# Attention sums: six additions on the GpSimd engine and one column sum a head instead of three and three

## What was changed

All six blocks of j = 1, 2 and 3 are now added by POOL to the blocks of j = 0, so PE makes the sum over keys once, from j = 0. A later addition into the same block waits for the one before it. The values of j = 1, 2 and 3 stand together in unit 6 (before: units 2, 4 and 6), and the one sum stands in unit 10 behind the values of j = 0 of the next head (before: sums in units 6, 7 and 8).

```diff
-ADDS = T - 1
-SUMS = T - 1
+ADDS = UNITS2 - T
...
-                to = prob_0[:, h.n % 2, unit_pass2(v)[1]]
+                j, i = unit_pass2(v)
+                if j > 1:
+                    pool.wait_ge(S["added"], h.g * ADDS + [unit_pass2(w) for w in range(T, UNITS2)].index((j - 1, i)) + 1)
+                to = prob_0[:, h.n % 2, i]
                 nc.gpsimd.tensor_tensor(to, to, prob_j[:, v - T], ALU.add).then_inc(S["added"], 1)
...
                             if v < T:
-                                wait(act, S["sums"], (h.g - 1) * SUMS)
+                                wait(act, S["sums"], h.g - 1)
                             else:
                                 wait(act, S["values"], (h.g - 1) * T + unit_pass2(v)[0] + 1)
-                                if v < T + ADDS:
-                                    wait(act, S["added"], (h.g - 1) * ADDS + v - T + 1)
-                                else:
-                                    wait(act, S["sums"], (h.g - 1) * SUMS + T - unit_pass2(v)[0])
+                                wait(act, S["added"], (h.g - 1) * ADDS + v - T + 1)
...
-            def sums(h, j):
-                if j == T - 1 and h.n == 0:
+            def sums(h):
+                if h.n == 0:
                     wait(pe, S["SG"], h.bt.num)
-                if j == 0:
-                    pe.wait_ge(S["added"], (h.g + 1) * ADDS)
+                pe.wait_ge(S["added"], (h.g + 1) * ADDS)
                 for e in range(NE):
-                    ins = nc.tensor.matmul(b_sum[D * e:D * e + D, P * j:N].rearrange("p (i q) -> p i q", q=P),
-                                           k["ones_n"][:, h.n], prob_of(h, j, e),
-                                           start=(h.n == 0 and j == T - 1), stop=False, skip_group_check=True)
+                    ins = nc.tensor.matmul(b_sum[D * e:D * e + D].rearrange("p (i q) -> p i q", q=P),
+                                           k["ones_n"][:, h.n], prob_of(h, 0, e),
+                                           start=(h.n == 0), stop=False, skip_group_check=True)
                 ins.then_inc(S["sums"], 1)
...
                 if ending.real():
-                    if u in (2, 4, 6):
-                        values(ending, u // 2)
-                    if u in (6, 7, 8):
-                        sums(ending, (3, 2, 0)[u - 6])
+                    if u == 6:
+                        for j in range(1, T):
+                            values(ending, j)
                 if u == 10 and begun.real():
                     values(begun, 0)
+                if u == 10 and ending.real():
+                    sums(ending)
```

## What the kernel has to compute

```python
q = jnp.einsum('bsnd,neod->bneso', sx, wq)
scores = jnp.einsum('bnesd,bntd->bnest', q, k) * d ** 0.5 + causal
att = jax.nn.softmax(scores, axis=-1)
qkv = jnp.einsum('bnest,bntd->bnesd', att, v)
...
mixed = jnp.einsum('bnsed,bnse->bnsd', out.reshape(b, nh, s, ne, d), gs)
hn = layernorm(mixed + resid, ln_g, ln_b)
```

## Where the time went without the edit

| what | before |
|---|---|
| time, median of 3 runs | 1397.75 us (1394.0 to 1402.49) |
| the profiled execution's own time | 1401.32 us |
| its span | 1399.5 us |
| PE busy | 1183.4 us, 85% |
| DVE busy | 1059.5 us, 76% |
| POOL busy | 731.4 us, 52% |
| ACT busy | 661.2 us, 47% |
| PE in the chain that ended last | 50% |
| DMA in that chain | 10% |
| DVE in that chain | 8% |

### One profiled run, no edit

How to read it: one execution, slowest core, us unless ns; L and a number is a source line. 1 busy time by engine, 2 the same in 40 slices (tenths; PEclk the granted TensorE clock), 3 DMA queues, 4 the chain that set the end, 5 groups by cost and what they waited for, 6 DMA issues and landing times.

```text
span 1399.5 us, 22422 instructions
## 1 busy us (share of the span) xinstructions
PE 1183.4 (85%) x7590; PEld 620.3 (44%) x7590; DVE 1059.5 (76%) x2713; ACT 661.2 (47%) x1265; POOL 731.4 (52%) x643
## 2 busy tenths in 40 slices
PE   2767666753998999999999999999999999999952
PEld 2444434421444444444445454454545454444421
DVE  5788998842676877878787788878787787878732
ACT  2666665630444544545454554545454454545421
POOL 3566666550223554546556555654655454655753
PEclk9988888875799999999999999999999999999975
DMA  4322222006665637364655646455563736465000
GB/s 135 113 76 76 76 75 68 1 15 90 92 93 76 85 62 106 63 85 73 92 88 79 99 70 85 72 80 87 91 84 63 107 62 85 70 94 76 10 8 7
DMA packets 76833, 103.94 MB, mean 74 GB/s; under 512 B 8496, under 2 KB 35536, under 8 KB 76720
## 3 DMA queue, kind: packets, MB, share of 16 engines
q1 hardware_dynamic: 76720, 102.51, 44.1%
HBM read 21.36 MB, written 4.19 MB: 18 GB/s over the span
## 4 chain that ended last, share of the span: by engine, by line
PE 50%; DMA 10%; DVE 8%; issue 4%; ACT 2%; POOL 2%; SPq 2%; ACTq 0%; POOLq 0%; DVEq 0%
PE b_p L1167 12%; PE b_out L1204 8%; PE b_sum L1217 7%; PE b_p L1184 7%; DMA QS<-q 5%; DMA QS<-mrow 4%; PE b_tail L1301 3%; PE b_p L1187 3%; PE b_tail L1155 2%; PE b_p L1172 2%; DVE b_p L880 1%; DVE fx L966 1%; DVE minus_max L894 1%; PE b_tail L1275 1%; PE b_tail L1278 1%
## 5 line engine op out<-in xcount | busy, mean ns | idle before, releaser
L880 DVE CUSTOM_DVE_ANT_0 b_p<-b_p,causal 128x512 f32<-128x512 f32 (+1 forms) x512 | 317.3, 633 | 99.6 <-PE b_p L1167 98.0
L830 POOL TENSOR_TENSOR s_prob<-s_prob,s_prob_j 128x512 f32<-128x512 f32 x192 | 255.1, 1350 | 262.4 <-PE b_out L1204 257.0
L1167 PE MATMUL b_p<-KS,QS 96*128 96x512 f32 (+3 forms) x1024 | 339.3, 389 | 15.5 <-DVE s_row_max L880 8.6
L1145 ACT ACTIVATE s_prob_j<-b_p 128x512 f32<-128x512 f32 x384 | 223.3, 596 | 191.5 <-PE b_p L1184 136.8
L1184 PE MATMUL b_p<-QS,KS 98*128 98x512 f32 x640 | 284.9, 446 | 11.6 <-DMA QS<-mrow 10.7
L1167 PEld LDWEIGHTS b_p<-KS,QS 96*128 96x128 f32 x1024 | 176.7, 195 | 243.6 <-DVE s_row_max L880 100.3
L1145 ACT ACTIVATE s_prob<-b_p 128x512 f32<-128x512 f32 x256 | 152.7, 597 | 243.2 <-PE b_p L1184 169.9
L885 DVE TENSOR_REDUCE s_row_max<-b_p 128x2 f32<-128x512 f32 (+1 forms) x192 | 132.4, 690 | 67.7 <-PE b_p L1172 66.9
L1184 PEld LDWEIGHTS b_p<-QS,KS 98*128 98x128 f32 x640 | 127.0, 199 | 28.0 <-issue 14.8
L544 PE MATMUL b_hp<-probT,hs 128*128 128x512 f32 x128 | 75.9, 702 | 65.4 <-DVE probT L350 65.4
L1204 PE MATMUL b_out<-s_prob_j,V 128*32 128x384 f32 (+2 forms) x1536 | 124.6, 397 | 4.1 <-ACT s_prob_j L1145 4.0
(11 more groups left out here) (161 smaller groups left out, 1995.3 us busy)
## 6 DMA issues: line engine op xcount, KB each, us to landing
QS<-q SPq DMA_DIRECT2D x192, 256.0 KB, 6.1
adj<-in_adj SPq DMA_DIRECT2D x16, 1024.0 KB, 5.4
KS<-s SPq DMA_DIRECT2D x48, 256.0 KB, 5.6
live<-live SPq DMA_DIRECT2D x64, 128.0 KB, 9.4
x_all<-in_x SPq DMA_DIRECT2D x16, 256.0 KB, 5.7
sxT<-sxT_all SPq DMA_DIRECT2D x16, 256.0 KB, 5.8
out<-fo SPq DMA_DIRECT2D x16, 256.0 KB, 5.8
QS<-mrow SPq DMA_DIRECT2D x64, 16.0 KB
```

Of the source, the lines that this page charges most:

```text
L830: nc.gpsimd.tensor_tensor(to, to, prob_j[:, v - T], ALU.add).then_inc(S["added"], 1)
L880: nc.vector.tensor_tensor_reduce(out=src, in0=src, in1=k["causal"][:, N - width:N], scale=1.0, scalar=-3e38, op0=ALU.add, op1=ALU.max, acc ...
L1145: nc.scalar.activation(prob(h, v).rearrange("p e q -> p (e q)"), b_p2[:, v % 2], ACT.Exp, scale=SCALE).then_inc(S["p2_exp"], 1)
L1167: ins = nc.tensor.matmul(bank[:, i], QS[0:KROWS, h.n, e, P * tile:P * tile + P], KS[0:KROWS, h.bt.par, h.n, 0:width], start=(i == 0), stop ...
```

## Timing with the edit

The kernel now needs 7.0% more time.

The changed kernel takes 1496.69 us (median of 4 runs, 1495.24 to 1497.39) against 1399.58 us before (median of 4 runs, 1394.0 to 1402.49): 97 us more, a ratio of 1.0698 with a 95% interval of 1.0661 to 1.0735. It was forecast at 1384 us.

What follows compares the result with a forecast made beforehand. PE was taken to bound the stage; of 70 us saved there, losses in step 3 and partial gains in steps 0 and 2 left some 14 us: 1384 us, 8 times in 10 between 1345 and 1412.

Steps and rivals of the forecast that it cites:

- step 3: Last step of a batch: additions between POOL's mixes make the last mix about 3 us later; net loss about 2 us.
- the first term: PE without the sums of j = 2 and 3: 1.1 us a head saved, 70 us over 64 heads.
- the row maxima's transfer: Steps 0 and 2: PE comes sooner to the block needing row maxima from DMA, keeping only part of the gain.
- the second term: Three more POOL additions, 4.1 us a head: room over a batch (241 of 300 us), none in step 3.
- a gain of 1 us: Net of all four steps, about 1 us a batch over 16 batches: some 14 of the 70 us.

## Looking back

### Why the prediction was wrong

**The main cause.** The three more additions a head on POOL cost 88 of the 97 us: with them narrowed to 4 of 128 queries, every order and wait kept, the kernel took 1408.7 us instead of 1496.7; put into the kernel before, at full width and with all matmuls kept, they made it 1496.9 us. That the second figure is the changed kernel's own is in part chance: there the sum itself waits for the additions, 1.7 us a batch, as it doesn't in the changed kernel. About 72 of the 88 us are POOL's time in its fixed order: two powers that take as long as an addition (1.30 us), but hardly touch SBUF, in place of each narrowed addition brought the kernel from 1408.7 to 1481.2 us. On the other side nothing came in: with the additions narrowed, the 70 us of matmuls taken off PE shortened the kernel by nothing (1408.7 us against 1401.6 us before, run beside it).

**Right: POOL has no room in step 3, and its lateness there is passed on.** In step n = 3, the last of the four steps of a batch, POOL also makes the four mixes, the weighed sums of the experts' outputs. The prediction had the last of them come 3 us late and DVE wait for it. In the changed kernel it ended 16.2 us after the step's first addition, before 12.0: 4.2 us later. DVE's waits for mixes came to 2.1 us for the last and 1.1 us for the second a batch, and narrowing the additions in that step alone brought back 49 us, 3.1 us a batch. The mechanism holds; that the price is so close to 3 us is partly luck, for it is made of two waits and not of the last mix's lateness alone.

**Wrong, the first term: the saving on PE.** The prediction took 1.1 us a head as saved, kept it whole in step 1 and for the most part in steps 0 and 2, because PE was busy 289.79 of 300 us. The work did go away, but the kernel's time didn't. The windows of the kernel before and of the one with narrow additions, 450 to 1300 us (columns: us, then busy time of PE, PEld, DVE, ACT, POOL, then PE's clock, DMA share, GB/s):

```profile
450.00:1300.00 850.00, 823.71 (x5798) 416.89 (x5794) 693.00 (x1748) 419.80 (x794) 473.46 (x419) 0.98 0.55 81
```

```profile
450.00:1300.00 850.00, 765.11 (x4927) 422.47 (x4927) 677.92 (x1748) 410.70 (x793) 511.08 (x585) 0.96 0.55 81
```

Both stretches hold 55 heads (1,320 matmuls of the values of j = 1 to 3 at 24 a head, in each). PE's busy time fell from 823.71 / 55 = 14.98 to 13.91 us a head, and its idle time rose from 0.48 to 1.54 us. All that was saved became waiting. Most of it is waiting for DVE (kernel with narrow additions, 450 to 1300 us: microseconds in total, times, longest):

```profile
PE b_p L1167 <- DVE s_row_max L883: 22.2, 56, 0.7
PE b_out L1204 <- DVE OT L1011: 14.1, 13, 1.2
PE b_tail L1288 <- ACT fxT L1129: 13.0, 13, 1.5
PE b_tail L1300 <- DVE wo L952: 11.2, 26, 0.6
PE b_p L1184 <- DMA QS<-mrow: 8.6, 10, 1.1
PE b_p L1167 <- DVE s_row_max L888: 7.5, 27, 0.3
```

The four lines that name DVE are 55.0 us; before, PE's waits for DVE in that stretch were 5.6 us. The waits that hang on transfers, the third and fifth line, are 21.6 us, before 12.4; the row maxima's transfer, which the prediction named, is 8.6 of them, before 5.7. The chain that ended last shows what DVE and ACT were late for (same kernel, one batch in order of time: start, us, what):

```profile
784.29 11.45 DMA QS<-q
795.91 0.40 issue
796.32 0.78 ACT fxT L1129
797.14 1.79 PE b_tail L1288 x8
...
821.61 0.69 POOL half_sum L804
822.37 0.47 POOL mixed L809
822.91 0.47 POOL mixed L811
823.40 0.70 DVE sum_a L961
```

The transfer of a coming head's queries sets the time in step 2, and the mixes, with DVE behind them, in step 3, with hardly any extra additions. So PE was the busiest engine, but the batch was already set about as tightly by a loop through DMA and by one through POOL and DVE. That is read from the waits and the chain; no run shortened a transfer or a mix to show it.

**Wrong, the second term: additions only in step 3.** The prediction charged the other steps nothing for the additions, since POOL has room over a batch (241 of 300 us). With the additions narrowed in step 3 alone, the kernel took 1447.4 us; narrowed in all steps, 1408.7. The other steps cost 39 us, 2.4 us a batch. One such place is step 1, where POOL makes an addition for the feed-forward net, h (timeline, kernel after):

```profile
813.88 3.75 POOL L832 TENSOR_TENSOR s_prob<-s_prob,s_prob_j 128x512 f32<-128x512 f32 x3 [0.79 <-ACT s_prob_j L1144]
...
817.59 1.26 POOL L851 TENSOR_TENSOR h<-h,fxT 128x512 f32<-128x512 f32 x1
...
818.91 0.66 PE L1154 MATMUL b_tail<-ident,h 128*128 128x128 f32 x4 [1.49 <-POOL h L851]
```

The addition for h stands behind four additions instead of three, and PE, which transposes h next, stands still for 1.49 us; with all extra additions narrowed that wait was 6.3 us in 14 batches, 0.45 us each. So it is about 1 of the 2.4 us; where the rest falls is not worked out. Room over the batch says nothing on what stands behind an instruction in its order.

**The sum.** A batch: forecast a gain of 1 us. Measured: the additions cost 88 / 16 = 5.5 us where about 3 were charged, and the sums brought 0 of 4.4 us where all but a small part was kept; with narrow additions the kernel is 0.4 us a batch slower than before.

**What the grouping did.** Little: with the values back in their three units the changed kernel took 1487.2 us, 9.5 us less. With the extra additions narrowed it was the other way round: with the values back in their units and the sum in unit 8 the kernel took 1434.4 us, in the new grouping 1408.7.

### What to carry to other kernels

A busy share of 97% makes an engine the first to look at, not the only bound: before work is taken off it, look for the loops through other engines and DMA that take about as long, since the saving can stop at the nearest of them. Work moved to an engine with room on average is charged by its order: list what stands behind the new instructions in each step and who waits for it. And taking work from TensorE can cost time: without the sums, in the old order and with narrow additions, the kernel was slower than with them, at a lower granted clock (0.90 against 0.97).

### What the runs showed of the hardware that was not expected

**Less work on TensorE, and a longer time.** Two kernels have the extra additions narrowed to 4 of 128 queries and PE's work in the old order, and differ in the sums of j = 2 and 3 on PE: without them the kernel took 1434.4 us, with them 1406.5 us, and the intervals of the two ratios to the kernel before (1.0130 to 1.0271, 1.0021 to 1.0079) lie apart. The granted clock over 850 us was 0.90 without and 0.97 with them, over the whole span 0.869 to 0.888 in the three shorter runs without and 0.901 to 0.913 in the seven with. Time and clock go together within one execution too: in the profile without the sums the four batches from 455 us took 63.0 us each at a clock of 0.95, the eight from 707 us 67.5 us each at 0.86. One place where the clock fell, in five-microsecond windows (changed kernel with narrow additions; columns as above):

```profile
790.00:795.00 5.00, 5.00 (x29) 2.54 (x25) 3.36 (x10) 2.78 (x6) 5.00 (x4) 1.00 1.06 138
795.00:800.00 5.00, 3.46 (x14) 2.56 (x13) 2.70 (x12) 1.97 (x4) 4.25 (x6) 0.73 0.71 126
800.00:805.00 5.00, 5.00 (x36) 2.89 (x36) 1.13 (x8) 1.00 (x2) 1.05 (x1) 0.59 0.76 92
805.00:810.00 5.00, 3.78 (x32) 2.48 (x34) 4.81 (x13) 2.72 (x6) 0.00 (x0) 1.00 0.00 2
```

PE had stood still for 1.54 us up to 797.14, waiting for ACT behind the query transfer. In windows of one microsecond the granted clock was 1.00 up to 797 us, 0.50, which is 1.2 GHz, from 798 to 804 us, with PE busy all the time, and 1.00 again from 805 us. Idle time did not always bring it down: from 805 to 810 us PE was idle for 1.22 us in all, and the clock was 1.00. At the lower clock the block of values took 2.79 us (at 800.27), against 1.50 us for the same 24 matmuls at the full clock (at 817.94). The Trainium skill, in "TensorE: Matmul & The Clock Gate", section "Part 1: The HAM clock gate (the "warmup" mystery)", says that the clock is either 1.2 or 2.4 GHz and that the lower is what an idle engine gets; the trace shows the same two levels, with 2.79 against 1.50 us, the lower one behind the idle time and into the work that followed. In the changed kernel the clock takes its part too: 49.5 heads in 850 us (1,188 matmuls of the values) with PE busy for 734.26 us are 14.83 us a head, where 13.91 would do by the run with narrow additions. That the clock is the whole reason why the run without the sums is slower is argued from these rows; no run held the clock fixed.

**An addition on GpSimd holds VectorE's small instructions on SBUF.** The variance's last step on DVE, 128x16, took 174 ns in the mean before and 1,111 ns after (450 to 1300 us in both). One of them (timeline, kernel after):

```profile
799.98 1.27 POOL L832 TENSOR_TENSOR s_prob<-s_prob,s_prob_j 128x512 f32<-128x512 f32 x1 [1.78 <-ACT s_prob_j L1144]
800.17 1.11 DVE L974 TENSOR_SCALAR var_a<-var_a 128x16 f32<-128x16 f32 x1
```

It starts in the addition and ends, at 801.28, with it (801.25). With two powers in place of each extra addition it isn't held (timeline of that run):

```profile
795.93 0.56 POOL L839 TENSOR_TENSOR power_out<-power_in,neg_half 128x1 f32<-128x1 f32 x1
796.12 0.17 DVE L985 TENSOR_SCALAR var_a<-var_a 128x16 f32<-128x16 f32 x1
```

DVE's row maxima, which read PSUM, took 633 ns before and after. The Trainium skill, in "SBUF — State Buffer", section "Who interferes with whom", says that GpSimd and VectorE share a pair of SBUF ports, that instructions of VectorE with two SBUF inputs and those in its two-port modes need it, and that the one that comes second waits for the whole instruction of the other. For the additions the trace agrees: 1.11 us beside one, 0.17 us in the kernel before. For the power it does not: DVE's instruction started 0.19 us into a power of 0.56 us, which reads SBUF too, and took its usual 0.17 us. The price of the holding is about the 15.5 us between the run with two powers (1481.2 us) and the changed kernel, as far as the powers stand for the additions' time.

**A power on GpSimd has a large fixed part.** 128x1 took 0.56 us, 128x2 0.74 us and 128x16 2.9 us in the same run, which is about 0.40 us and 0.16 us more for each element of a row, an estimate from the first and the last. The 1.3 us expected for 128x2 were worked out from 128x4 (1.53 us, in another phase, on other data) and 128x16 in the trace before, and were off by almost a half: the 128x4 row does not lie on this line, and why is open.
